# Feed-forward weight tiles in twos, in every second step in place of one in each step

### What is the reference?

```python
xn = _layernorm(x)
s = _L0_attn_ref(xn, Wq, Wk, Wv, Wo)
# feed-forward, on the last row of each of the 4 sequences
thought = x_norm[:, -1, :] @ agg_w + agg_b                   # 4 x 1024
for _ in range(4):
    t = layer_norm(thought, pn_gamma, pn_beta)
    t = gelu(t @ d1_w + d1_b)                                # 1024 x 4096
    thought = thought + (t @ d2_w + d2_b)                    # 4096 x 1024
broadcast = (thought @ bc_w + bc_b)[:, None, :]
gate = sigmoid(x @ gate_w + gate_b)
g = silu(layer_norm(x + gate * broadcast))
out = x + s * g
```

### Which lines change?

Only the lists of steps change. In sequences 0 to 2, steps 2 to 17 took a d1 tile each and steps 19 to 31 the 16 d2 tiles, steps 22, 23 and 26 two of them; now steps 2, 4, ... 16 take two d1 tiles each, and 19, 21, 23, 25, 27, 29, 30 and 31 two d2 tiles each. In the last sequence 26 steps had tiles, ten of them two; now 18 have two each. In all, 113 steps had tiles and 66 have them, with the same tiles in the same order.

```diff
         for b in range(B - 1):
-            for t in range(D1_TILES):
-                TILES_AT[b][2 + t].append(t)
-            for t, s in enumerate((19, 20, 21, 22, 22, 23, 23, 24, 25, 26, 26, 27, 28, 29, 30, 31)):
-                TILES_AT[b][s].append(D1_TILES + t)
-
-        for t, s in enumerate((2, 3, 4, 5, 6, 7, 8, 9, 10, 10, 11, 11, 12, 12, 13, 14, 16, 17, 18, 19, 20, 20, 21, 21,
-                               22, 22, 23, 23, 24, 24, 25, 26, 29, 29, 30, 30)):
-            TILES_AT[B - 1][s].append(t)
+            for n, s in enumerate((2, 4, 6, 8, 10, 12, 14, 16, 19, 21, 23, 25, 27, 29, 30, 31)):
+                TILES_AT[b][s] += [2 * n, 2 * n + 1]
+
+        for n, s in enumerate((2, 4, 6, 8, 10, 11, 12, 13, 17, 19, 20, 21, 22, 23, 24, 25, 29, 30)):
+            TILES_AT[B - 1][s] += [2 * n, 2 * n + 1]
```

### What does the profiler show before the change?

How to read it: one execution, slowest core, us unless ns; L and a number is a source line. 1 busy time by engine, 2 the same in 40 slices (tenths; PEclk the granted TensorE clock), 3 DMA queues, 4 the chain that set the end, 5 groups by cost and what they waited for, 6 DMA issues and landing times. The chain is left out here.

```text
span 2239.6 us, 35984 instructions
## 1 busy us (share of the span) xinstructions
PE 2158.8 (96%) x13433; PEld 1605.7 (72%) x13433; DVE 1467.3 (66%) x3265; ACT 840.9 (38%) x1793; POOL 239.3 (11%) x510
## 2 busy tenths in 40 slices
PE   7999999999999999999999999988999999999998
PEld 6666666766666676666676666657888888888886
DVE  6465677665667657567665566585676676767767
ACT  2254554444554435455343445462111111111111
POOL 2100111010002011011101000010101010010100
PEclk9999999999999999999999999999999999999999
DMA  7486459533447734545853354545333334243331
GB/s 255 137 275 216 129 186 298 167 134 120 152 159 251 245 104 149 179 137 193 283 173 119 122 185 165 201 165 184 141 109 144 122 122 143 101 150 99 144 132 56
DMA packets 174383, 366.57 MB, mean 164 GB/s; under 512 B 13320, under 2 KB 111880, under 8 KB 159904
## 3 DMA queue, kind: packets, MB, share of 16 engines
q1 hardware_dynamic: 168240, 348.30, 46.6%
q0 software_dynamic: 5568, 14.79, 1.9%
q10 hardware_dynamic: 432, 1.57, 0.2%
HBM read 284.79 MB, written 79.72 MB: 163 GB/s over the span
## 5 line engine op out<-in xcount | busy, mean ns | idle before, releaser
L805 ACT ACTIVATE pt<-t_ps 128x512 f32<-128x512 f32 x432 | 237.4, 595 | 475.4 <-PE t_ps L1090 474.9
L1022 PE MATMUL j_ps<-x_hi,w 128*128 128x512 f32 x1232 | 411.4, 404 | 0.0
L814 ACT ACTIVATE probs<-probs,neg_max 128x660 f32<-128x660 f32 (+5 forms) x512 | 356.8, 703 | 45.3 <-DVE neg_max L1344 45.0
L1344 DVE CUSTOM_DVE_ANT_0 probs<-s_ps,mask 128x660 f32<-128x660 f32 (+5 forms) x512 | 322.2, 667 | 68.4 <-PE s_ps L1057 66.6
L1747 PE MATMUL out_ps<-wo,w 128*128 128x512 f32 x1536 | 353.4, 389 | 2.6 <-DVE w L1804 2.6
L1747 PEld LDWEIGHTS out_ps<-wo,w 128*128 128x128 f32 x1536 | 288.3, 188 | 62.7 <-issue 3.0
L1747 PE MATMUL gate_ps<-x_hi,w 128*128 128x512 f32 x1024 | 281.5, 391 | 4.8 <-PEq L468 4.8
L1022 PEld LDWEIGHTS j_ps<-x_hi,w 128*128 128x128 f32 x1232 | 231.0, 190 | 54.4 <-issue 6.6
L1090 PE MATMUL t_ps<-ident,probs 128*128 128x128 f32 x1728 | 240.6, 280 | 24.4 <-DVE x_lo L1332 12.2
L1057 PE MATMUL s_ps<-k_hi,q 64*128 64x330 f32 (+5 forms) x1664 | 251.5, 330 | 8.8 <-DVE q L1316 5.6
L1057 PEld LDWEIGHTS s_ps<-k_hi,q 64*128 64x128 f32 x1664 | 160.0, 185 | 118.8 <-issue 61.6
(11 more groups left out here) (182 smaller groups left out, 2317.5 us busy)
## 6 DMA issues: line engine op xcount, KB each, us to landing
fw<-in_L_ffn_d_w_dram SPq DMA_DIRECT2D x128, 1024.0 KB, 5.3
w<-WT SPq DMA_DIRECT2D x36, 1024.0 KB, 5.7
w<-XS SPq DMA_DIRECT2D x64, 512.0 KB, 6.4
XS<-x_hi SPq DMA_DIRECT2D x32, 512.0 KB, 6.9
XS<-x_lo SPq DMA_DIRECT2D x32, 512.0 KB, 8.0
Y<-y SPq DMA_DIRECT2D x256, 64.0 KB, 2.1
b_x<-in_L_attn_x_dram SPq DMA_DIRECT2D x32, 512.0 KB, 4.1
b_y<-Y SPq DMA_DIRECT2D x32, 512.0 KB, 6.5
```

What stands on the lines that cost most here:

```text
L805: act.activation(pt[:, m % PT_SLOTS, :, :], bank[:, :].rearrange("p (h q) -> p h q", q=P), ACT.Copy).then_inc(pt_ready, 1)
L814: act.activation(probs[:, slot, 0:width], probs[:, slot, 0:width], ACT.Exp, bias=neg_max[:, slot:slot + 1], scale=-1.0, accum_out=row_sum[ ...
L1022: last = pe.matmul(bank_of((kind, b, n)), w[:, slot, wp * C + c * P:wp * C + c * P + P], xs[:, c, bass.ts(ch, BANK)], start=i == 0, stop=i ...
L1344: dve.tensor_tensor_reduce(out=probs[:, slot, 0:width].rearrange("p (a n) -> p a n", a=parts), in0=s_ps[head % 2][:, :].rearrange("p (a n) ...
```

### How fast was the old version?

| what | before |
|---|---|
| median of 3 runs | 2237.75 us (2233.9 to 2241.33) |
| the profiled execution | 2241.33 us, span 2239.6 us |
| PE busy | 2158.8 us, 96% |
| DVE busy | 1467.3 us, 66% |
| ACT busy | 840.9 us, 38% |
| window 130 to 1500 us of the span: PE, DVE busy | 1327.51, 881.34 of 1370 us |
| granted TensorE clock in that window | 1.00 |
| sums of tiles into `rows` by DVE (L1423, L1421) | 100 and 13, median 692 ns each |
| loads of d1 and d2 tiles, issue to landing, median | 5.3 us |

### What was expected?

The prediction took TensorE as the bound, busy 1327.51 of 1370 us in the steps. Its terms, -6 (pairs) + 20 (lost cover) - 4 (x_lo) + 1 (loads) = +11 us, gave 2248 us, 2236 to 2258 in 8 of 10 cases.

### Faster or slower?

Run time went up by 0.75%.

| what | before | after |
|---|---|---|
| median | 2241.15 us (6 runs) | 2256.85 us (6 runs, 2254.43 to 2259.42) |
| ratio | 1 | 1.0075, 95% interval 1.0061 to 1.009 |
| span of the profiled execution | 2239.6 us | 2252.7 us |
| PE busy, DVE busy | 2158.8, 1467.3 us | 2152.7, 1435.7 us |
| sums of tiles into `rows` by DVE | 113 | 66 |

The change makes the kernel 0.75% slower, about 16 us, although TensorE and VectorE both have less to do. The profile after, its page: the span, the busy times, and the groups of costly instructions with busy time, mean ns of one, and the idle time of the engine just before them with what ended it.

The account below looks back on a forecast made before the run.

Parts of the forecast that it names:

- The bound, and the sums that count for nothing: TensorE bounds the steps; removing 47 of VectorE's 113 sums, about 32 us, gains nothing by itself.
- Two tiles in a row save a little: On TensorE a second tile adds 0.86 us; each of 47 moved tiles saves about 0.13 us, 6 us in all.
- Lost cover: Before the second scores of emptied steps, TensorE waits for masks, 0.3 to 0.8 us by width; cost 20 us.
- The step that failed: x_lo: In emptied steps that turn x, no sum stands before x_lo; of 12.2 us of waits, 4 us come back.
- The loads: Loads have two steps' time for two tiles, except in the last sequence, where waits cost 1 us.
- The sum: Whole kernel: -6 + 20 - 4 + 1 = +11 us, about 2248 us; slower by over 0.3% given 0.66.

### Why was the prediction right in its direction and missed one term?

The kernel became slower because TensorE now stands idle where the moved tiles used to run. In each step it makes the scores of one pair of heads, turns (transposes) some blocks, may take tiles, and then makes the scores of the second pair, for which VectorE must have masked the first. In most of the 47 steps that lost their tile (the emptied steps) no other work stands there, and TensorE's waits for the result of the masks (`neg_max`) rose from 0.9 to 17.6 us, against a loss of 15.7 us between the medians.

- **The bound, and the sums that count for nothing.** Forecast: VectorE does 32 us less, and none of it shortens the end. DVE busy fell by 31.6 us and the kernel became slower. This held.
- **Two tiles in a row save a little.** Forecast: the second costs TensorE 0.86 us where one alone costs 1.00, and hides no wait. Of the 53 steps with a second tile 50 grew by 0.82 to 0.92 us. The other three, in which weights are turned as well, grew by only 0.25 us: there the second tile did hide 0.6 us of a wait. In fact 53 tiles move (six of the 47 emptied steps had held two), so the saving is about 53 x 0.13 = 7 us, not 6.
- **Lost cover is the main cause.** Forecast: without its tile a 660-column step stands about 0.8 us until both masks are done, a four-block step 0.5, a two-block step 0.3, in all 20 us. Emptied steps of these widths gave back 0.23, 0.50 and 0.63 us of the tile's 1.00, so they lost 0.77, 0.50 and 0.37 us. Where a projection stands in the same place as the tile did, nothing was lost. With three projection matmuls put into the gaps of 34 emptied steps, and the pairs of tiles kept, the waits for `neg_max` fell from 17.6 to 1.2 us and the kernel to 2238.89 us, 1.0005 of before (0.999 to 1.0019). The same matmuls moved in the kernel before made it slower, 1.0032 (1.0019 to 1.0046). The main part of the loss is thus shown to be this wait.
- **The step that failed: x_lo.** Some steps also turn a block of the next sequence's x: TensorE turns it into a bank, ScalarE copies it from there to `x_hi`, VectorE then takes `x_lo`, and only then can the next turns use the bank. Forecast: where an emptied step turns x, VectorE comes to `x_lo` earlier because no sum stands before it, and 4 us come back. Instead the waits for `x_lo` rose from 12.2 to 17.2 us, a term of the wrong sign and 9 us off; no wait became shorter by more than 0.01 us, and all of the growth is in two emptied steps of each of the first three sequences. I had looked at VectorE's queue only; the copy `x_hi` on ScalarE comes first, and there two exponentials stand ahead of it. In the larger case, step 22, 660 columns wide, the two tiles had given ScalarE time to get through most of them; without the tiles TensorE waited 1.79 us in place of 0.57, and the step took 11.17 us at a granted clock of 1.00 (11.55 where the clock fell to a mean of 0.85) against 11.43, though 1.86 us of tiles had left. With the copies put ahead of the exponentials the wait fell to 0.52 us and the step took 9.90 us. The Trainium skill, PSUM — Partial Sum Buffer, section "Engine vs sequencer instructions", says that ScalarE's queue is strictly first in, first out; the trace agrees, the copies began at 689.17 us, as the second exponential ended, though the turns of x had ended by 688.34.
- **The loads.** Forecast: 1 us of waits for tiles in the last sequence. Landing went from 5.3 to 6.5 us in the median, but TensorE, its weight loads counted in, waited 0.6 us for tiles in the whole span, against 2.3 before. This term was not needed.
- **The sum.** Forecast +11 us, 2248 us, range 2236 to 2258; measured +15.7 us between the medians, 2256.85 us, inside the range near its upper end. With the waits as measured, 16.7 + 5.0 - 7 = +14.7 us; this is no full account, as small waits that rose or fell elsewhere are left out. With 5 us in place of -4 for x_lo the forecast's own sum would have been +20 us, so its other terms are together a few us too high and took back a part of that error. That is luck.

### What carries over to other kernels?

Work that an engine does between two parts of a chain may be free, because it fills a wait that the profile does not show as long as it is filled: 0.9 us of waits for masks showed here before the tiles were moved, 17.6 after. Before work is gathered into fewer places, ask of each place that is emptied what the next instruction there waits for, on every engine in the chain, and set the length of that wait against the length of the work. Here the places that held a projection as well lost nothing, and those with nothing else lost 0.3 to 0.9 us of the tile's 1.00. If gathering is wanted all the same, put other work of about the same length into the hole.

### What did the runs show of the hardware?

Cutting a run of matmuls in two is not free. Three projection matmuls taken out of their product and put between a feed-forward tile and the scores held TensorE for 0.89 us where three inside the product take about 0.69, and 34 such cuts made the kernel before slower, 2248.1 against 2239.71 us, ratio 1.0032. The same shows from the other side in the tiles: the eight matmuls of a tile alone take 1.00 us, eight more behind them 0.86. Where TensorE waits anyway, most of this cost does not show: with the same cuts in the changed kernel a step of 660 columns that had lost its tile took 10.31 us, 0.93 less than with the tile in the kernel before, of the 1.00 that the tile takes.
